# Transposes issued by ScalarE instead of SyncE, and a down weight converted one chunk a step

## The chip, the cores and the metric

The kernel runs on one NeuronCore of a Trainium2 chip. Its five engines work side by side, each through its own program, and meet at semaphores: TensorE (PE in the profile, with its weight loads PEld), VectorE (DVE), ScalarE (ACT), GpSimd (POOL) and SyncE (SP), which here only issues DMAs. The metric is device time in microseconds for one launch, the median of the runs.

## The reference

The input is x of 32 batches, 128 rows, 512 columns, a context of the same shape and 32 lengths. Two blocks follow one another, each added to its input:

```python
# attention: 8 heads on the layer-normed x, keys and values both the context, d = 16
attn = softmax(s * einsum('bhdq,bhdk->bhqk', qh, kh))        # 512 x 512 per head
x = x + einsum('bhqk,bhdk->bhdq', attn, vh)
# feed-forward: a shared expert and 8 experts, 2 of them per token (T = 4096 tokens, D = 512, F = 256)
shared = silu(h @ shared_gate_w) * (h @ shared_up_w) @ shared_down_w
top_val, top_idx = top_k(h @ router_w, 2)                    # probs = sigmoid(top_val)
expert = silu(p * h @ gate) * (p * h @ up) @ down_w[e]        # for the two experts of a token
x = x + shared + sum of the token's two experts
```

where h is the layer norm of x. Matrix products are made in split float16: a high and a low part of each operand, three products of them.

## The kernel before

The attention stage takes the first part of the program. While it runs, its engines also scale and split the gate and up weights. It is not touched by the change.

The feed-forward stage works on tiles of 128 tokens. Its shared part is a loop of `FFN_STEPS` = 41 steps (`B` = 32 tiles and `HOLD` = 9), written out for each engine in the same order, step s on every engine. In step s

- SP loads tile s + 8 of x (`load_x2`), transposes the rows of tile s + 2 (`turn_rows`), in some steps finishes the attention's last batches (`finish`, steps 1, 4, 6, 8), in even steps up to 14 loads 512 KB of the experts' down weights, and writes out the result of the shared tile j - 3;
- ACT makes `norm_rows(s + 2)` (f_xn) and `high_rows(s + 2)` (the high half in f_rows), then `silu(j)` and `high_hidden(j - 1)`;
- DVE makes the statistics of tile s + 5, the two largest router logits of tile s - 1 (`top`), in every fourth step the choices of four tiles (`choose`) or their places in the lists (`place`), the low half of the rows of tile s + 2 (`low`), and for the shared expert `hidden(j)`, `low_hidden(j - 1)` and `accumulate(j - 2)`;
- PE makes `gate_up(j)`, the router's product of tile s, every fourth step `rank`, then the transposes of hidden j - 1 and `down(j - 2)`;
- POOL makes the scales of the norms, two tiles at a time in even steps (`scale_rows`), and scatters the tokens' entries into the experts' lists in DRAM (`list_tokens`, four indirect DMAs in an even step, `list_pads`, 16 in step 8).

j is `TILE_AT[s]`: 23 of the first 32 steps have a tile of the shared expert, steps 0, 3, 7, 10, 14, 17, 21, 24 and 28 have none, and the last nine steps have one each without a router. A transposed tile has 16 increments on `xt_loaded[t % 3]`; the router of tile t and `gate_up` wait for it, and `high_rows(t + 3)` waits before it writes the same buffer of f_rows again.

The down weights of the eight experts are 16 chunks. ACT squares two chunks a step in the eight steps from `D_FROM` (`square_down`), PE sums them in step `D_STEP` = `D_FROM` + 8, DVE reads the sums in the next step, and POOL makes a scale of them (`scale_of`: nine small operations, the fifth is d_scale) and the experts' scales. From step `D_STEP` + 2 on, ACT scales chunks into d_staged (`stage_down`, which waits for the low part of the chunk two before), copies their high halves (`high_down`), and POOL subtracts (`low_part`).

When all entries are in DRAM, POOL reads the two lists back (`load_list`), DVE makes token ids of them, PE turns them in step `LIST_STEP` = 38, and POOL gathers rows of x by these ids (`gather`). Then 71 expert tiles follow, of twelve gate_up and six down matmuls each.

The order of all this is written by hand, in loops over the steps. Steps are held together by semaphores alone. The lines that the text names: L1135 the transpose, L1107 and L1146 loads and results, L1160 the down weights' load, L1222 to L1228 a scale, L1262 to L1270 the chain up to d_unscale, L1285 `low_part`, L1294 and L1304 the scatters, L1315 the list's load, L1347 a gather, L1425 `low`, L1464 to L1485 `choose`, L1492 to L1496 `place`, L1658 and L1664 `norm_rows` and `high_rows`, L1672 `silu`, L1679 `high_hidden`, L1688 `square_down`, L1697 and L1702 `stage_down` and `high_down`, L1802 the router, L1816 `gate_up`, L1836 `down`, L1847 `rank`, L1863 the totals, L1878 the turn of the list, L1893 the turn of gathered rows.

Of the kernel before, what the change touches and what calls it, by code (L numbers as in the profile page):

```python
# [29 lines left out]
F32 = mybir.dt.float32  # L30
# [55 lines left out]
def live(n, count=B):  # L86

    return 0 <= n < count if isinstance(n, int) else True
# [749 lines left out]
UNSET = -1e30  # L838
UNSET_LIMIT = -1e29
D_CHUNKS = E * FC  # L840
D_FROM = 16
D_STEP = D_FROM + D_CHUNKS // 2
LIST_STEP = B + HOLD - 3
FINISH_AT = (1, 4, 6, 8)
# [90 lines left out]
def feed_forward(nc, ctx, first, later, before, x2_dram, list_dram, down_w, out, keep):  # L935
# [64 lines left out]
    hid_t = later["hid_t"]  # L1000
    d_squares = later["d_squares"]
    d_staged = later["d_staged"]
    listed = d_staged[0:LIST_TILES].rearrange("i k (p c) -> i k p c", c=ENTRY)
    down_flat = later["down"]
    down_16 = down_flat[:, :].bitcast(F16)
    down_in = down_flat[:, :].rearrange("p (e c n) -> p e c n", e=E, c=FC)
# [114 lines left out]
    def turned(eng, j):  # L1121
        eng.wait_ge(xt_loaded[j % ROW_RING], 16 * (j // ROW_RING + 1))

    def turn_rows(sp, t):

        if t < XT_FIRST:
            sp.wait_ge(first_steps, 3 * (t + 1))
        else:
            sp.wait_ge(row_low, t - XT_FIRST + 1)
        if t == XT_FIRST:  # L1130
            sp.wait_ge(before["w_low_done"], W_CHUNKS)
            sp.wait_ge(before["o_written"], 64 * B)
        if t >= XT_RING:
            sp.wait_ge(gu_done, t - XT_RING + 1)
        sp.dma_start_transpose(out=xt_at(t), in_=rows[:, t % ROW_RING]).then_inc(xt_loaded[t % ROW_RING], 16)  # L1135

    def first_turns(sp):
        for t in range(XT_FIRST):
# [2 lines left out]
    def sync(sp):  # L1141
        finish = before["sync"](sp, {"clear_lists": clear_lists, "first_x2": first_x2, "first_turns": first_turns})

        def write_out(j):
            sp.wait_ge(acc_done, j + 1)
            sp.dma_start(out[j], x2_at(j)).then_inc(out_written[j % X_RING], 16)  # L1146

        sp.wait_ge(before["pv_done"], STEPS * B)
        for t in range(X_FIRST, X_AHEAD):
            load_x2(sp, t)  # L1150
        for s in range(FFN_STEPS):
            j = TILE_AT[s]
            if live(s + X_AHEAD):
                load_x2(sp, s + X_AHEAD)
            if live(s + ROW_AHEAD) and s + ROW_AHEAD >= XT_FIRST:
                turn_rows(sp, s + ROW_AHEAD)
            if s in FINISH_AT:
                finish(FINISH_AT.index(s))
            if s % 2 == 0 and live(s // 2, E):
                sp.dma_start(down_in[:, s // 2], down_w[s // 2].rearrange("(c p) n -> p c n", p=P))\  # L1160
                    .then_inc(down_loaded, 16)
            if j is not None and live(j - 3):
                write_out(j - 3)
        for j in range(B - 3, B):
            write_out(j)
        drain_ring(sp, out_written, B)
# [68 lines left out]
    def gpsimd(pool):  # L1235
# [73 lines left out]
        def load_list():  # L1309

            pool.wait_ge(rows_done, 1)
            pool.wait_ge(d_low_done, D_CHUNKS)
            pool.wait_ge(entry_written, 16 * (2 * E + TOP * B))
            for k in range(2):
                G.indirect_dma_start(  # L1315
                    out=listed[:, k].rearrange("i p c -> i (p c)"), out_offset=None, in_=list_dram,
                    in_offset=bass.IndirectOffsetOnAxis(ap=row_u[0:LIST_TILES, k:k + 1], axis=0))\
                    .then_inc(list_loaded, 16)
# [3 lines left out]
        for s in range(FFN_STEPS):  # L1322
            if (s + AHEAD) % 2 == 1 and live(s + AHEAD) and s + AHEAD > X_FIRST:
                scale_rows(pool, (s + AHEAD) // 2)
            if s == FINISH_AT[0] + 1:
                residual(B - 2)
            if s == FINISH_AT[1] + 1:
                residual(B - 1)
            g, r = divmod(s - GROUP - 2, GROUP)
            if 0 <= g < GROUPS_T and r in (0, 2):  # L1330
                list_tokens(g, r // 2)
            if s == 2 * GROUP:
                list_pads()
            if s == D_STEP + 1:
                scale_of()
                expert_scales()
            if s > D_STEP + 1:
                for n in itertools.islice(low_parts, 2):
                    low_part(n)
        load_list()  # L1340

        def gather(i):
            if i < G_RING:
# [304 lines left out]
    def scalar(act):  # L1648
# [93 lines left out]
        stages = iter(range(D_CHUNKS))  # L1742
        for s in range(FFN_STEPS):
            j = TILE_AT[s]
            staged = [n for n in itertools.islice(stages, 2 if s > D_STEP + 1 else 0)]
            if live(s + ROW_AHEAD) and s + ROW_AHEAD >= XT_FIRST:
                norm_rows(s + ROW_AHEAD)
            for n in staged:
                stage_down(n)
            if live(s + ROW_AHEAD) and s + ROW_AHEAD >= XT_FIRST:  # L1750
                high_rows(s + ROW_AHEAD)
            if s == LIST_STEP + 1:
                probabilities()
            if s == FFN_STEPS - 1:
                norm_gathered(0)
            if j is not None:
                silu(j)
                if live(j - 1):
                    high_hidden(j - 1)
            for n in staged:  # L1760
                high_down(n)
            if live(s - D_FROM, D_CHUNKS // 2):
                square_down(2 * (s - D_FROM))
                square_down(2 * (s - D_FROM) + 1)
# [306 lines left out]
```

## Time and profile before

| | us |
|---|---|
| median of 3 runs (lowest to highest) | 1306.63 (1303.77 to 1306.98) |
| the profiled execution | 1301.67 |
| its span, first to last instruction | 1299.2 |
| PE, POOL, ACT, DVE busy | 1153.1, 852.3, 902.1, 894.5 |
| attention, until | about 741 |
| shared tiles and routing | about 741 to 960 |
| expert tiles | about 960 to the end |

Times inside the program are microseconds from the span's start. A busy time counts the engine's own work, not its waits and not the issue of DMAs.

### The profile page before, as it was taken

What the parts mean: (1) busy time and instruction counts of PE and PEld (TensorE: products, weight loads), DVE (VectorE), ACT (ScalarE), POOL (GpSimd) and SP (SyncE); (2) the same over time, 40 slices, a digit from 0 to 9 for tenths busy, and PEclk for the clock granted to TensorE, in tenths of its full rate; (3) what the DMA queues carried; (4) which work ended last, traced back from release to release, by engine and by line L of the source; (5) the groups of instructions that cost most, each with busy time, mean ns of one, the idle gap of its engine ahead of it and who ended that gap; (6) DMA issues with size and microseconds to landing.
All of it is one profiled execution on the core that took longest, in us unless ns stands there. A gap on an engine that the chain in (4) does not pass through costs nothing.

```text
span 1299.2 us, 26973 instructions
## 1 busy us (share of the span) xinstructions
PE 1153.1 (89%) x9154; PEld 455.4 (35%) x9154; DVE 894.5 (69%) x1418; ACT 902.1 (69%) x1324; POOL 852.3 (66%) x1114
## 2 busy tenths in 40 slices
PE   2889899999999989999999876785899999999995
PEld 0222222222222222323323232342345555555553
DVE  6987899899989989999999584674643333333331
ACT  1687798799989878888888842555345655655653
POOL 6455576875699899999992347667625555555553
PEclk9998999899999999999999978897899999999998
DMA  4387665465556455656554699973136666666664
GB/s 133 105 242 240 214 171 151 135 176 155 168 141 182 138 165 145 195 146 180 159 152 133 176 259 137 184 128 67 49 116 106 117 119 114 115 112 117 123 118 67
DMA packets 163147, 190.09 MB, mean 146 GB/s; under 512 B 63742, under 2 KB 97534, under 8 KB 163016
## 3 DMA queue, kind: packets, MB, share of 16 engines
q1 hardware_dynamic: 144424, 150.65, 43.9%
q0 software_dynamic: 18592, 37.73, 16.8%
q8 instruction: 78, 1.28, 0.4%
q14 instruction: 53, 0.43, 0.1%
HBM read 109.15 MB, written 70.24 MB: 138 GB/s over the span
## 4 chain that ended last, share of the span: by engine, by line
PE 55%; DMA 11%; POOL 10%; ACT 7%; issue 7%; DVE 5%; SPq 3%; POOLq 0%; ACTq 0%; DVEq 0%
PE o_ps L765 17%; PE f_gu_ps L1905 10%; PE score_ps L746 8%; PE score_ps L727 8%; PE f_down_ps L1924 5%; DMA out_dram<-f_x,ids_all 4%; ACT probs L644 4%; POOL list_dram L1304 2%; ACT o_sb L651 2%; DVE neg_max L573 2%; PE f_gu_ps L1816 2%; DMA stack<-nm_rows 2%; DMA f_xt<-f_rows 1%; POOL list_dram L1294 1%; PE turn_ps L704 1%
## 5 line engine op out<-in xcount | busy, mean ns | idle before, releaser
L573 DVE TENSOR_REDUCE neg_max<-score_ps 128x2 f32<-128x1024 f32 x512 | 607.2, 1214 | 65.0 <-PE score_ps L727 60.4
L644 ACT ACTIVATE probs<-score_ps 128x1024 f32<-128x1024 f32 x512 | 522.0, 1023 | 95.7 <-PE score_ps L746 88.9
L765 PE MATMUL o_ps<-probs,v_t 128*32 128x256 f32 x4096 | 333.1, 397 | 18.6 <-ACT o_sb L651 16.9
L727 PE MATMUL score_ps<-stack 48*128 48x512 f16 x1024 | 205.4, 398 | 43.0 <-DMA stack<-split_dram 27.3
L746 PE MATMUL score_ps<-stack 50*128 50x512 f16 x1024 | 202.6, 392 | 5.1 <-DMA stack<-nm_rows 3.3
L1366 POOL DMA_INDIRECT out_dram<-f_x,ids_all x71 | 112.4, 1583 | 134.7 <-ACT f_x L1735 58.4
L1592 DVE SCALAR_TENSOR_TENSOR f_hid<-f_gu_ps,up_scale_all,f_gate 128x256 f32<-128x256 f32 x71 | 34.3, 484 | 208.0 <-ACT f_gate L1726 208.0
L1905 PE MATMUL f_gu_ps<-gate_up,f_xt 128*128 x636 | 145.9, 379 | 0.0
L765 PEld LDWEIGHTS o_ps<-probs,v_t 128*32 128x32 f32 x4096 | 82.9, 108 | 159.1 <-issue 151.0
L746 PEld LDWEIGHTS score_ps<-stack 50*128 50x128 f16 x1024 | 49.2, 93 | 203.6 <-issue 110.8
L1924 PE MATMUL f_down_ps<-f_down,f_hid_t 128*128 x426 | 103.4, 379 | 0.0
L727 PEld LDWEIGHTS score_ps<-stack 48*128 48x128 f16 x1024 | 51.1, 94 | 138.6 <-ACT probs L644 74.2
L1726 ACT ACTIVATE f_gate<-f_gu_ps,gate_scale_all 128x256 f32<-128x256 f32 x71 | 33.7, 475 | 87.1 <-PE f_gu_ps L1905 87.1
L1905 PEld LDWEIGHTS f_gu_ps<-gate_up,f_xt 128*128 128x128 f16 x636 | 62.2, 98 | 75.0 <-issue 0.2
L1347 POOL DMA_INDIRECT f_x_first<-x_dram,ids_all x71 | 69.3, 977 | 28.7 <-issue 18.3
L1735 ACT ACTIVATE f_x<-f_down_ps,y_scale_all 128x512 f32<-128x512 f32 x71 | 48.8, 687 | 46.6 <-PE f_down_ps L1924 45.0
L430 POOL TENSOR_SCALAR nm_scaled<-neg_max 128x16 f32<-128x16 f32 x64 | 16.5, 258 | 92.5 <-DVE neg_max L573 92.5
L1304 POOL DMA_INDIRECT list_dram<-p_entry,p_slot x64 | 64.8, 1012 | 17.8 <-issue 17.7
L1816 PE MATMUL f_gu_ps<-gate_up,f_xt 128*128 128x512 f16 x276 | 71.1, 413 | 0.0
L416 POOL TENSOR_SCALAR q_norm<-x_in,moments,q_scale 128x512 f32<-128x512 f32 x31 | 64.3, 2075 | 0.0
L1712 ACT ACTIVATE f_xn<-f_x_first,x_shift_all,x_scale_all 128x512 f32<-128x512 f32 x71 | 57.0, 803 | 4.3 <-DMA f_x_first<-x_dram,ids_all 4.0
L478 POOL TENSOR_SCALAR w_staged<-gate_up,w_scale 128x512 f32<-128x512 f32 x36 | 56.4, 1566 | 0.4 <-POOL w_unscale L469 0.2
(269 smaller groups left out, 1586.7 us busy)
## 6 DMA issues: line engine op xcount, KB each, us to landing
stack<-split_dram SPq DMA_DIRECT2D x384, 64.0 KB, 2.3
split_dram<-split_sb SPq DMA_DIRECT2D x64, 256.0 KB, 3.6
o_dram<-o_sb SPq DMA_DIRECT2D x128, 128.0 KB, 4.0
x_in<-in_x_dram SPq DMA_DIRECT2D x32, 256.0 KB, 3.6
ctx_sb<-in_ctx_dram SPq DMA_DIRECT2D x32, 256.0 KB, 3.9
gate_up<-in_L_ffn_gate_up_w_dram SPq DMA_DIRECT2D x8, 1024.0 KB, 6.4
num<-o_dram SPq DMA_DIRECT2D x32, 256.0 KB
x_again<-in_x_dram SPq DMA_DIRECT2D x32, 256.0 KB
```

The costliest lines, as they stand in the source:

```text
L416: nc.gpsimd.tensor_scalar(q_norm[:, :], x_in[:, p], moments[:, 0:1], q_scale[:, 1:2], ALU.subtract, ALU.mult).then_inc(q_normed, 1)
L573: nc.vector.tensor_reduce(neg_max[:, t % 2, pair // 2, :, column_of:column_of + 1], score_ps[:, (2 * n) % SCORE_RING], AX.X, ALU.max, nega ...
L644: nc.scalar.activation(probs[:, n % PROBS_RING], score_ps[:, slot], ACT.Exp, scale=1.0 / SCORE_SCALE)\
L727: last = nc.tensor.matmul(score_ps[:, (2 * n) % SCORE_RING, half], stack[rows, t % 2, 0, pair, g * P:(g + 1) * P], stack[rows, t % 2, 1, p ...
L746: last = nc.tensor.matmul(score_ps[:, (2 * (n + STEPS) + 1) % SCORE_RING, half], stack[rows, t % 2, 1, pair, g * P:(g + 1) * P], stack[row ...
L765: last = nc.tensor.matmul(o_ps[row:row + SLOT, cols], v_t[:, t % 2, g, 2 * pair + half, :], probs[:, n % PROBS_RING, half, q * L // 2:(q + ...
L1304: G.indirect_dma_start(out=entries, out_offset=bass.IndirectOffsetOnAxis(ap=slot[:, g, k, r:r + 1], axis=0), in_=entry[:, GROUP * g + r, k ...
L1347: G.indirect_dma_start(out=gathered_at(i), out_offset=None, in_=x_rows, in_offset=bass.IndirectOffsetOnAxis(ap=keep["ids"][:, i:i + 1], ax ...
L1366: G.indirect_dma_start(out=out_rows, out_offset=bass.IndirectOffsetOnAxis(ap=keep["ids"][:, i:i + 1], axis=0), in_=y_at(i), in_offset=None ...
L1816: last = nc.tensor.matmul(gu_ps[:, j % 2], xt_at(j)[:, x_part * DC + c], chunk_16(w16, E * DC + c, w_part), start=(x_part + w_part + c == ...
L1905: last = nc.tensor.matmul(gu_ps[:, j % 2], xt_at(j)[:, x_part * DC + c], w16[:, bass.ds(start, 2 * F)], start=(x_part + w_part + c == 0), ...
L1924: last = nc.tensor.matmul(down_ps[:, j % 2], hid_t[:, j % 2, h_part, c], down_16[:, bass.ds(start, D)], start=(h_part + w_part + c == 0), ...
```

## The change

`turn_rows` is called from ACT's program, after `silu(j)` and before `high_hidden(j - 1)`, for the tiles from 3 on; the first three stay on SP, and ACT waits for their landing once. SP's program keeps the plain transfers and loads the down weights in steps 2 to 9. `D_FROM` is 14 (so `D_STEP` is 22), and chunks are staged, copied and subtracted one a step, in steps 24 to 39. The list is read into the transposed rows' buffer instead of d_staged, in step 36 of POOL, after the step's scatters and low part, with a wait for the last three transposes instead of one for all low parts.

```diff
-D_FROM = 16
+D_FROM = 14
...
-    listed = d_staged[0:LIST_TILES].rearrange("i k (p c) -> i k p c", c=ENTRY)
+    listed = rows[0:LIST_TILES, 0:2].bitcast(F32).rearrange("i k (p c) -> i k p c", c=ENTRY)
...
-    def turn_rows(sp, t):
+    def turn_rows(eng, t):
...
         if t == XT_FIRST:
-            sp.wait_ge(before["w_low_done"], W_CHUNKS)
-            sp.wait_ge(before["o_written"], 64 * B)
+            for k in range(XT_FIRST):
+                turned(eng, k)
+            eng.wait_ge(before["w_low_done"], W_CHUNKS)
+            eng.wait_ge(before["o_written"], 64 * B)
...
-        sp.dma_start_transpose(out=xt_at(t), in_=rows[:, t % ROW_RING]).then_inc(xt_loaded[t % ROW_RING], 16)
+        eng.dma_start_transpose(out=xt_at(t), in_=rows[:, t % ROW_RING]).then_inc(xt_loaded[t % ROW_RING], 16)
...
-            if live(s + ROW_AHEAD) and s + ROW_AHEAD >= XT_FIRST:
-                turn_rows(sp, s + ROW_AHEAD)
             if s in FINISH_AT:
                 finish(FINISH_AT.index(s))
-            if s % 2 == 0 and live(s // 2, E):
-                sp.dma_start(down_in[:, s // 2], down_w[s // 2].rearrange("(c p) n -> p c n", p=P))\
+            if live(s - 2, E):
+                sp.dma_start(down_in[:, s - 2], down_w[s - 2].rearrange("(c p) n -> p c n", p=P))\
...
-            pool.wait_ge(d_low_done, D_CHUNKS)
+            for t in range(B - ROW_RING, B):
+                turned(pool, t)
...
             if s > D_STEP + 1:
-                for n in itertools.islice(low_parts, 2):
+                for n in itertools.islice(low_parts, 1):
                     low_part(n)
-        load_list()
+            if s == LIST_STEP - 2:
+                load_list()
...
-            staged = [n for n in itertools.islice(stages, 2 if s > D_STEP + 1 else 0)]
+            staged = [n for n in itertools.islice(stages, 1 if s > D_STEP + 1 else 0)]
...
                 silu(j)
-                if live(j - 1):
-                    high_hidden(j - 1)
+            if live(s + ROW_AHEAD) and s + ROW_AHEAD >= XT_FIRST:
+                turn_rows(act, s + ROW_AHEAD)
+            if j is not None and live(j - 1):
+                high_hidden(j - 1)
```

## Rows read from the trace of the kernel before

**Rows 1.** The page, the granted clock of PE in 40 slices of the span

```profile
PEclk9998999899999999999999978897899999999998
```

**Rows 2.** Stretches: length, busy PE, PEld, DVE, ACT, POOL, then PEclk, DMA share, GB/s

```profile
745.00:960.00 215.00, 159.51 (x1026) 77.19 (x1024) 127.91 (x511) 95.94 (x188) 133.99 (x174) 0.86 0.72 137
960.00:1260.00 300.00, 299.43 (x1584) 161.41 (x1583) 101.33 (x201) 176.11 (x327) 162.09 (x127) 1.00 0.64 115
813.00:862.00 49.00, 37.91 (x278) 18.30 (x278) 34.62 (x143) 29.48 (x65) 31.83 (x46) 0.90 1.11 180
```

**Rows 3.** Waits, 745 to 960: who for whom, us in total, times, longest

```profile
PE f_vals_ps L1802 <- DMA f_xt<-f_rows: 25.4, 7, 9.8
...
PE f_plan_ps L1847 <- DVE p_either L1475: 14.8, 2, 12.7
...
PE f_plan_ps L1863 <- DVE p_count L1485: 5.5, 1, 5.5
```

**Rows 4.** Timeline of PE: start, us, instruction, idle before it and releaser

```profile
770.93 0.48 PE L1802 MATMUL f_vals_ps<-router,f_xt 128*128 128x8 f16 x12 [2.82 <-DMA f_xt<-f_rows]
771.27 5.28 PE L1816 MATMUL f_gu_ps<-gate_up,f_xt 128*128 128x512 f16 x12
...
840.05 2.75 PE L1816 MATMUL f_gu_ps<-gate_up,f_xt_first 128*128 128x512 f16 x12
...
844.49 2.75 PE L1816 MATMUL f_gu_ps<-gate_up,f_xt_first 128*128 128x512 f16 x12
...
921.97 3.72 PE L1816 MATMUL f_gu_ps<-gate_up,f_xt_first 128*128 128x512 f16 x12
```

**Rows 5.** The pad scatters (durations ns, first and last start), and ACT's norm(14)

```profile
L1294 POOL DMA_INDIRECT list_dram<-p_entry,p_pad_slot x16: 954/958/1130, 785.8 to 804.9; - x16
...
807.41 0.81 ACT L1658 ACTIVATE f_xn<-f_x,f_norms 128x512 f32<-128x512 f32 x1 [8.14 <-POOL f_norms L1228]
```

**Rows 6.** Timelines of ACT (one step with squares, norm(26)) and DVE (choose)

```profile
843.39 0.38 ACT L1679 ACTIVATE f_hid_t<-f_ht_ps 128x256 f16<-128x256 f32 x1
843.67 0.62 ACT L1688 ACTIVATE f_d_squares<-f_down 128x512 bf16<-128x512 f32 x1
...
845.05 0.80 ACT L1658 ACTIVATE f_xn<-f_x_first,f_norms 128x512 f32<-128x512 f32 x1
845.88 0.63 ACT L1664 ACTIVATE f_rows<-f_xn 128x512 f16<-128x512 f32 x1
...
862.38 0.80 ACT L1658 ACTIVATE f_xn<-f_x,f_norms 128x512 f32<-128x512 f32 x1
...
846.52 0.17 DVE L1464 CAST p_which<-f_top_idx 128x8 f32<-128x8 uint32 x1
...
847.86 0.68 DVE L1425 TENSOR_TENSOR f_rows<-f_xn,f_rows 128x512 f16<-128x512 f32 x1
```

**Rows 7.** Transposes issued from 809 to 861: ns to issue, and us to landing

```profile
L1135 SPq DMA_TRANSPOSE f_xt<-f_rows x9: 1244/1702/3409, 813.8 to 853.0; - x9
...
DMA to landing us min/median/max: 3.9/7.2/12.0
```

**Rows 8.** Timelines of POOL (d_scale) and ACT (the third chunk staged)

```profile
875.32 0.20 POOL L1266 TENSOR_TENSOR d_scale<-d_tmp 128x8 f32<-128x8 f32 x1
...
887.57 0.72 ACT L1697 ACTIVATE f_d_staged<-f_down,d_scale 128x512 f32<-128x512 f32 x1 [7.79 <-POOL f_down L1285]
```

**Rows 9.** Timelines of POOL, PE and ACT around the list and the first gather

```profile
938.86 0.96 POOL L1304 DMA_INDIRECT list_dram<-p_entry,p_slot  x1 [0.30 <-issue]
...
953.28 0.97 POOL L1347 DMA_INDIRECT f_x_first<-x_dram,ids_all  x1 [7.34 <-DVE x_shift_all L1576]
...
949.35 0.28 PE L1878 MATMUL f_plan_ps<-ident,p_ids_f 71*128 71x71 f32 x1 [1.90 <-DVE p_ids_f L1569]
...
958.04 0.60 PE L1893 MATMUL f_vals_ps<-ident,f_xn 128*128 128x128 f32 x4
...
956.63 0.81 ACT L1712 ACTIVATE f_xn<-f_x_first,x_shift_all,x_scale_all 128x512 f32<-128x512 f32 x1 [1.61 <-DMA f_x_first<-x_dram,ids_all]
```

More of the change, by code:

```diff
@@ L1122, in turned @@
         eng.wait_ge(xt_loaded[j % ROW_RING], 16 * (j // ROW_RING + 1))
-    def turn_rows(sp, t):
+    def turn_rows(eng, t):
         if t < XT_FIRST:
-            sp.wait_ge(first_steps, 3 * (t + 1))
+            eng.wait_ge(first_steps, 3 * (t + 1))
         else:
-            sp.wait_ge(row_low, t - XT_FIRST + 1)
+            eng.wait_ge(row_low, t - XT_FIRST + 1)
         if t == XT_FIRST:
-            sp.wait_ge(before["w_low_done"], W_CHUNKS)
-            sp.wait_ge(before["o_written"], 64 * B)
+            for k in range(XT_FIRST):
+                turned(eng, k)
+            eng.wait_ge(before["w_low_done"], W_CHUNKS)
+            eng.wait_ge(before["o_written"], 64 * B)
         if t >= XT_RING:
-            sp.wait_ge(gu_done, t - XT_RING + 1)
-        sp.dma_start_transpose(out=xt_at(t), in_=rows[:, t % ROW_RING]).then_inc(xt_loaded[t % ROW_RING], 16)
+            eng.wait_ge(gu_done, t - XT_RING + 1)
+        eng.dma_start_transpose(out=xt_at(t), in_=rows[:, t % ROW_RING]).then_inc(xt_loaded[t % ROW_RING], 16)
     def first_turns(sp):
```

## Prediction

> **What bounds the kernel now.** I read the page's slices of the span first, and of them the granted clock of TensorE (PE): 9 tenths and more almost everywhere, 7 and 8 tenths around slices 24 to 29 [rows 1]. Something leaves PE without work there. The table by stretches says the same in microseconds: from 745 to 960 us, the shared tiles and the routing, PE is busy 159.5 of 215, and from 960 to 1260, the expert tiles, 299.4 of 300 [rows 2]. So the expert stage is bound by PE, the change does not touch it, and whatever the change does moves its start, now at 960. In the attention stage nothing is changed.
>
> In the 215 us the waits of PE tell what is missing [rows 3]: 25.4 us for DMA transposes ahead of the routers (the largest group of that kind), 14.8 for `p_either` (choose on VectorE, DVE), 5.5 for `p_count`. The rest is lost in half-clock stretches behind such waits: a gate_up of twelve matmuls takes 2.75 us, and 5.28 after an idle of 2.82 [rows 4]. A full tile step costs PE 4.44 us (844.49 - 840.05, two gate_ups without a wait between them).
>
> The question for each wait is whether anything else is late just behind it. I go by four parts of the stage. A step is one pass of the 41-step loop; "norm(t)" is ScalarE's (ACT) first operation on tile t, made in step t - 2.
>
> **Part A, up to norm(14) at 807.41.** Here lies the longest transpose wait, 9.8 us at the router of tile 11 [rows 3]. It is worth nothing. GpSimd (POOL) runs from 771 to 807 without a pause: eight token scatters, then the 16 pad scatters of step 8, which start between 785.8 and 804.9, and only then the scale of tiles 14 and 15, on which norm(14) waits 8.14 us [rows 5]. Faster transposes reach this wall earlier and wait longer. Could the wall come earlier? POOL's chain begins behind the `rden_rows` load, which SyncE (SP) issues late today because it stands behind a transpose waiting for its rows. That goes away, some 4 us. But the chain also needs DVE's moments of tile 11, and with each transpose in ACT's program the chain xn, high, low, issue becomes serial, which delays them by as much. I take 0, between -4 and +3.
>
> **Part B, norm(14) to norm(26), 807.41 to 862.38: 55.0 us now** [rows 5, 6]. The change puts a transpose on ACT in every step. The trace has its issue on SP only: 1.24 us at least, a median of 1.70 in this stretch, 3.41 at most [rows 7]. I take 1.25, as ACT's own queue holds one or two transposes and nothing else; the ends for the twelve steps are 0 (the issue fully beside ACT's own running operations) and 1.8 on average. ACT's step with squares is then a closed chain [rows 6]: high_hidden 0.28 (843.39 to 843.67), two squares 1.38 (to 845.05), xn 0.83 (to 845.88), high 0.63, DVE's low 0.69, together 1.38 with the hand-overs, issue 1.25: 5.12 us, and 4.84 in a step without a tile. Against PE's 4.44 and 0.46 this is the slower of the two. Steps 14 to 21 hold the squares, five with a tile and three without: 25.6 + 14.5 = 40.1. The four other steps (12, 13, 22, 23) cost 3.74 each, 15.0. DVE is later than ACT in some: its low_hidden, accumulate, stats and top make 2.3 us against ACT's 1.46, +0.7 in two steps; choose adds 1.34 (its first cast at 846.52, the low behind it at 847.86 [rows 6]), of which 0.85 shows, twice; place adds 1.0 once. Sum 40.1 + 15.0 + 1.4 + 1.7 + 1.0 = 59.2, so **+4.2**. The 10.3 us of transpose waits of PE in this part go, since landings of 3.9 to 12.0 us [rows 7] have two such steps of room, but ACT is late next and gives it back.
>
> **Part C, norm(26) to gate_up of step 33, 862.38 to 921.97: 59.6 us now** [rows 4, 6]**.** Here the conversion of `down` two chunks a step makes ACT wait for POOL's low parts, 7.79 us at 887.57 [rows 8], DVE's low waits behind ACT, choose behind that, and PE behind choose: 12.7 for `p_either` and 5.5 for `p_count`, the two other entries of [rows 3]. With one chunk a step: d_scale comes from POOL behind the scale, four scatters and five small operations of steps 22 and 23, about 3.8 us into step 24, where ACT wants it after 0.8: a wait of 3.0. Count from d_scale. What POOL has to do up to the first low part is unchanged: the rest of the chain, a scale, four scatters and one low part, 12.05 us in the trace (875.52, the end of the operation that starts at 875.32, to 887.57 [rows 8]). But ACT asks for chunk 2 a step later, at 9.5 instead of 4.3, so 2.6 are left of 7.8. ACT's step is hid 0.28, xn 0.83, stage 0.62, high and low 1.38, issue 1.25, high_down 0.53: 4.9. Step 28 starts at 3.8 + 2 x 4.9 + 2.6 + 4.9 = 21.1, choose there lets PE go at 24.0, and four tile steps of PE with 0.8 for the last choose follow: 42.6 after d_scale, 46.4 after norm(26). **-13.2.** Bounds: -18.2 (both waits gone, nothing in their place) less 4 us of half clock, so -22; and -6, if POOL's scatters of steps 26 and 28 keep ACT waiting as now.
>
> **Part D, step 33 to the first expert tile, 38.0 us now.** Two things get later. The second half of the last scatters (step 36 of POOL) now stands behind low part 11, which needs ACT's high_down of step 35: 2.45 us after gate_up of step 35. Four scatters follow, of which the last starts 4.0 later, and from the start of the last scatter to PE's turn of the list the trace has 10.5 (938.86 to 949.35) [rows 9]: 16.95 in all. PE is there after three tile steps of 4.1 (4.44 without the router), 12.3. The wait is 4.65 in place of 2.05: +2.6. An idle of that size had a half clock behind it (2.82 did, 1.90 did not [rows 4, 9]): +2.5. And low parts 13 to 15 now stand ahead of the gathers. The last needs high_down of step 39, so the first gather can start at about 956.7 on today's scale, not at 953.28 [rows 9]; its 3.35 us to xn (956.63) and xn's 0.8 end at 960.9, and PE turned these rows at 958.04: +2.9. **+8.0**, between +3 and +11. The list load itself no longer waits for all low parts, which is worth nothing: it waited last for the landing of the scatters.
>
> The earlier `down` loads (steps 2 to 9) and the list in `rows` cost nothing: the loads end before the squares, and the last transposes landed long before the list load.
>
> **Sum:** 0 + 4.2 - 13.2 + 8.0 = -1.0 us. The profiled execution took 1301.67 (span 1299.2), 5 us under the median 1306.63 of the runs, so profiled 1300.7, and **1305.6** for the median.
>
> **A rule weighed against the change.** In the trace transposes take 3.9 to 12.0 us to land while the engines' share is 1.11 in that stretch [rows 2, 7]. The Trainium skill (DMA: Bandwidth & Descriptors, Issuing engines are not separate DMA queues) says that DMAs from several engines share the same 16 engines and that a second issuer saves only issue time. By that rule landings stay as they are and the sum above stays too, as it needs only landings under 10 us; the fast rival below loses its ground.
>
> **Rivals.** (1) *ACT has room after all* (chance 0.30). The issue runs while the engine still works on silu and high_hidden (0.47 and 0.38), so a step with squares is 4.3 us, and landings drop to 3.9 us, the least of part B. Part B becomes 55 - 8 = 47, the sum -8 - 13.2 + 8.0 = -13.2: 1293.4. For it: PE's duty is low there, and SP no longer orders transposes behind 256 KB copies. Against it: the issue is a wait for DVE's low in ACT's own program, with nothing of ACT's queued ahead of it that could cover it.
> (2) *The issue on ACT is as long as on SP* (0.22). Backed-up transposes took up to 3.41 us to issue, with a mean near 1.8 from 809 to 861 [rows 7]. Now SP runs ahead with copies, and each such stall holds xn, high and silu. 12 steps x 0.55 = 6.6 more in part B, 2 in part C: 1314. It decides from a mean issue of about 1.6 us.
> (3) *Converting one chunk a step does not lift the wait* (0.08): POOL stays the pace of part C, -6 in place of -13.2 and some clock: 1315.
>
> **Chances.** Forecast 0.36, of it 0.22 within 0.3% (about what can be told from no change, 3.9 us), 0.05 under, 0.09 over; rival 1 0.30, 0.29 under; rival 2 0.22, of it 0.19 over; rival 3 0.08 over; 0.04 for anything else, even. Faster 0.36, same 0.27, slower 0.37. The forecast alone has 1297 to 1314 (bounds of the parts, not all at one end); with the rivals the range is 1290 to 1320.
>
> **What would show it.** Right: ACT's issue line near 1.25 us, 29 times; in part B PE waits for transposes nearly gone, but norm(14) to norm(26) 57 to 61 us, with ACT the engine that does not wait; norm(14) within 4 us of 807; the wait for `p_either` near tile 28 under 5 us; PE's wait for the list 4 to 5 us and a new one near 3 us at the first turn of gathered rows. Wrong: part B under 52 us (rival 1), issues above 1.6 us (rival 2), a wait of ACT for low parts above 5 us (rival 3), or an expert stage that takes another time than now.

## The result and the profile after

The changed kernel takes 1318.43 us (median of 4 runs, 1315.41 to 1323.45) against 1306.81 (1303.77 to 1307.04) of the kernel before beside it: a ratio of 1.0105, with a 95% interval of 1.0076 to 1.0135. It is slower by 1%; 1305.6 was forecast. The profiled execution took 1315.41 us, its span 1313.6.

The four parts of the prediction, cut at the same instructions in both traces (attention's last product, norm(14), norm(26), gate_up of step 33, first expert gate_up). Columns: stretch, its length, busy PE, PEld, DVE, ACT, POOL with their counts, granted clock, DMA share, GB/s. Before:

```profile
740.35:807.41 67.06, 48.18 (x352) 23.38 (x345) 38.53 (x167) 23.22 (x39) 35.93 (x48) 0.82 1.08 210
807.41:862.38 54.97, 41.56 (x309) 20.02 (x306) 38.91 (x160) 33.91 (x75) 36.45 (x52) 0.91 1.03 168
862.38:921.97 59.59, 38.40 (x242) 18.47 (x243) 27.44 (x117) 29.68 (x55) 42.07 (x54) 0.79 0.30 65
921.97:959.99 38.02, 36.01 (x174) 17.64 (x172) 23.04 (x68) 13.25 (x26) 19.53 (x21) 0.97 0.28 87
```

After:

```profile
743.26:818.12 74.86, 46.66 (x346) 22.47 (x339) 38.83 (x167) 23.00 (x39) 35.29 (x48) 0.79 1.00 209
818.12:882.01 63.89, 44.88 (x307) 21.58 (x306) 37.99 (x160) 33.95 (x75) 36.22 (x53) 0.87 0.73 125
882.01:929.03 47.02, 36.19 (x253) 17.79 (x252) 28.30 (x116) 24.11 (x46) 36.12 (x48) 0.89 0.33 78
929.03:974.66 45.63, 38.21 (x173) 18.08 (x172) 23.25 (x68) 18.34 (x36) 25.17 (x26) 0.93 0.23 75
```

| part | before | forecast | after |
|---|---|---|---|
| A, to norm(14) | 67.1 | +0 | +7.8 |
| B, to norm(26) | 55.0 | +4.2 | +8.9 |
| C, to gate_up of step 33 | 59.6 | -13.2 | -12.6 |
| D, to the first expert tile | 38.0 | +8.0 | +7.6 |

In A and B the busy times of DVE, ACT and POOL are those of before to within 1 us; what has grown is idle time. The expert stage has 338.9 us (974.66 to 1313.6), 339.2 before. Attention's end lies 2.9 us later; it is the same program, and over the experiments below that point fell anywhere between 740.4 and 746.9, so I count this as spread between executions. The sum: 2.9 + 7.8 + 8.9 - 12.6 + 7.6 - 0.3 = 14.3, the difference of the spans (14.4) but for rounding. The medians differ by less, 11.6 us, so the parts say where the time went and not to the microsecond how much.

**Part A.** ACT at its start (start, us, instruction, idle before it and what ended it; ACTq is ACT's sequencer issuing a DMA):

```profile
744.20 0.80 ACT L1660 ACTIVATE f_xn<-f_x_first,f_norms 128x512 f32<-128x512 f32 x1
...
746.98 0.47 ACT L1674 ACTIVATE f_gate<-f_gu_ps,p_shared_scale 128x256 f32<-128x256 f32 x1
752.56 1.92 ACTq L1137 DMA_TRANSPOSE f_xt<-f_rows  x1
754.59 0.81 ACT L1660 ACTIVATE f_xn<-f_x_first,f_norms 128x512 f32<-128x512 f32 x1 [7.13 <-issue]
...
756.82 2.15 ACTq L1137 DMA_TRANSPOSE f_xt<-f_rows  x1
759.02 0.38 ACT L1681 ACTIVATE f_hid_t<-f_ht_ps 128x256 f16<-128x256 f32 x1 [2.59 <-issue]
```

and DVE beside it:

```profile
750.80 0.69 DVE L1385 BATCH_NORM_STATS2 f_stats<-f_x 128x6 f32<-128x512 f32 x1 [13.81 <-DMA f_x<-x_dram]
...
751.87 0.66 DVE L1427 TENSOR_TENSOR f_rows<-f_xn,f_rows 128x512 f16<-128x512 f32 x1
```

The same wait of DVE stood in the kernel before, and ACT did not stand behind it:

```profile
746.52 0.70 DVE L1383 BATCH_NORM_STATS2 f_stats<-f_x 128x6 f32<-128x512 f32 x1 [12.88 <-DMA f_x<-x_dram]
```

ACT reaches its first transpose, of tile 3, with nothing left to do. The low half of these rows is DVE's, and DVE stands at the statistics of tile 6 until a load of x lands. So ACT, too, now waits for that load: 7.13 us idle, 1.92 of them the issue, and norm(4) starts 11.3 us after attention's last product, where before it was 4.1. From there every step holds an issue of 1.25 to 3.4 us. The scales on POOL show what it does to the end of the part:

```profile
779.47 0.19 POOL L1222 TENSOR_SCALAR f_base<-f_moments 128x2 f32<-128x2 f32 x1 [6.29 <-DVE f_moments L1391]
...
789.58 0.19 POOL L1222 TENSOR_SCALAR f_base<-f_moments 128x2 f32<-128x2 f32 x1 [2.97 <-DVE f_moments L1391]
...
796.37 0.96 POOL L1294 DMA_INDIRECT list_dram<-p_entry,p_pad_slot  x1 [0.30 <-issue]
...
818.12 0.81 ACT L1660 ACTIVATE f_xn<-f_x,f_norms 128x512 f32<-128x512 f32 x1 [6.66 <-POOL f_norms L1228]
```

Before, POOL waited for the moments at neither of these two scales, and the pads began at 785.79 [rows 5]: 45.4 us after attention's last product, and 53.1 now. Ahead of the first of the two, POOL waits for the `rden_rows` load in both kernels. Before, and then now:

```profile
768.30 1.27 POOL L443 TENSOR_TENSOR num<-num,rden_rows 128x512 f32<-128x512 f32 x1 [8.34 <-DMA rden_rows<-rden_dram]
```

```profile
770.52 1.26 POOL L443 TENSOR_TENSOR num<-num,rden_rows 128x512 f32<-128x512 f32 x1 [3.66 <-DMA rden_rows<-rden_dram]
```

From attention's last product this operation starts 0.7 us sooner than before (27.3 for 28.0), where the prediction hoped for some 4. DVE's moments of tile 11, which the first of the two scales needs, start 36.0 us after it (779.22) for 26.4 before (766.70, 4.3 ahead of the scale at 770.99): that is the room which they had and have lost. Four issues stand on the chain that ended last in this part (the `--critical` view, ACT's queue alone):

```profile
767.16 1.20 ACTq L1137
774.74 1.25 ACTq L1137
779.26 1.35 ACTq L1137
783.89 3.16 ACTq L1137
```

**Part B.** One step with squares of the changed kernel, first ACT, then DVE:

```profile
851.95 1.25 ACTq L1137 DMA_TRANSPOSE f_xt<-f_rows  x1
853.30 0.39 ACT L1681 ACTIVATE f_hid_t<-f_ht_ps 128x256 f16<-128x256 f32 x1 [1.74 <-issue]
853.58 0.62 ACT L1690 ACTIVATE f_d_squares<-f_down 128x512 bf16<-128x512 f32 x1
...
854.95 0.80 ACT L1660 ACTIVATE f_xn<-f_x_first,f_norms 128x512 f32<-128x512 f32 x1
855.78 0.63 ACT L1666 ACTIVATE f_rows<-f_xn 128x512 f16<-128x512 f32 x1
...
857.17 1.25 ACTq L1137 DMA_TRANSPOSE f_xt<-f_rows  x1
```

```profile
851.22 0.69 DVE L1427 TENSOR_TENSOR f_rows<-f_xn,f_rows 128x512 f16<-128x512 f32 x1 [3.02 <-ACT f_rows L1666]
...
853.72 0.42 DVE L1451 TENSOR_TENSOR f_hid_t<-f_ht_ps,f_hid_t 128x256 f16<-128x256 f32 x1 [1.29 <-ACT f_hid_t L1681]
854.06 0.74 DVE L1456 SCALAR_TENSOR_TENSOR f_x<-f_down_ps,p_shared_scale,f_x 128x512 f32<-128x512 f32 x1
```

From issue to issue it is 5.22 us, and 5.12 was forecast. But there are two rings, not one. ACT's goes issue, high_hidden, squares, xn, high, low. DVE's goes low, *issue*, high_hidden, low_hidden, accumulate, stats, top, low, as high_hidden stands behind the issue in ACT's program and DVE's low_hidden behind high_hidden (its wait of 1.29 above). In a step with choose or place, DVE's ring is the longer. A step with choose, which holds the part's longest issue:

```profile
863.15 2.49 ACTq L1137 DMA_TRANSPOSE f_xt<-f_rows  x1
865.74 0.38 ACT L1681 ACTIVATE f_hid_t<-f_ht_ps 128x256 f16<-128x256 f32 x1 [3.75 <-issue]
...
869.92 1.25 ACTq L1137 DMA_TRANSPOSE f_xt<-f_rows  x1
```

There are 12 issues in this part, with a median of 1.25 us and the one of 2.49 as the longest. PE still waits 7.0 us for transposes ahead of the router's products, 5.5 of them at one, where the prediction had these waits nearly gone.

**The transfers.** The transposes' 7.61 MB have their own queue (q10) now, and landed in part B in 4.6 to 7.0 us, median 5.4; before it was 3.9 to 12.0, median 7.2 [rows 7]. In part A they landed in 4.5 to 11.1. The sum had assumed that shorter landings buy nothing, and the part is longer with them. The Trainium skill (DMA: Bandwidth & Descriptors, Issuing engines are not separate DMA queues) has it that engines' DMAs share the same 16 DMA engines; the 11.1 us landing from a queue with nothing else in it agrees, and so does e3_paced below.

**Parts C and D** came out near the forecast: ACT's wait for the third chunk's low part, 7.79 us before [rows 8], is 2.29, and PE waits longer for the list and for the first gathered rows, where [rows 9] has 1.90 and nothing:

```profile
896.46 0.72 ACT L1699 ACTIVATE f_d_staged<-f_down,d_scale 128x512 f32<-128x512 f32 x1 [2.29 <-POOL f_down L1285]
```

```profile
958.08 0.38 PE L1882 MATMUL f_plan_ps<-ident,p_ids_f 71*128 71x71 f32 x1 [3.25 <-DVE p_ids_f L1571]
...
972.66 0.66 PE L1897 MATMUL f_vals_ps<-ident,f_xn 128*128 128x128 f32 x4 [2.92 <-ACT f_xn L1714]
```

### The profile page after: what moved, and what is told of

Read it like the earlier page. It is cut to its first block, busy times and chain, and to the rows that moved or that the text cites. A ratio compares the mean times of both kernels' runs of the same rounds, so it can differ in the third digit from the quotient of the medians.

```text
span 1313.6 us, 26976 instructions
## 1 busy us (share of the span) xinstructions
PE 1155.3 (88%) x9154; PEld 455.4 (35%) x9154; DVE 894.6 (68%) x1418; ACT 901.4 (69%) x1324; POOL 852.6 (65%) x1114
## 3 DMA queue, kind: packets, MB, share of 16 engines
q10 hardware_dynamic: 30624, 7.61, 3.9%
q8 instruction: 79, 1.29, 0.4%
## 4 chain that ended last, share of the span: by engine, by line
PE 54%; DMA 10%; POOL 9%; ACT 8%; issue 7%; DVE 6%; SPq 4%; ACTq 2%; POOLq 0%; DVEq 0%
PE o_ps L765 16%; PE f_gu_ps L1909 10%; PE score_ps L746 8%; PE score_ps L727 8%; PE f_down_ps L1928 5%; DMA out_dram<-f_x,ids_all 4%; ACT probs L644 4%; DVE neg_max L573 2%; ACT o_sb L651 2%; SPq L263 2%; PE f_gu_ps L1820 2%; ACTq L1137 1%; DMA f_xt<-f_rows 1%; POOL list_dram L1294 1%; POOL list_dram L1304 1%
## 5 line engine op out<-in xcount | busy, mean ns | idle before, releaser
L1349 POOL DMA_INDIRECT f_x_first<-x_dram,ids_all x71 | 69.5, 979 | 21.5 <-issue 18.3
L1737 ACT ACTIVATE f_x<-f_down_ps,y_scale_all 128x512 f32<-128x512 f32 x71 | 48.8, 687 | 46.7 <-PE f_down_ps L1928 45.0
L1681 ACT ACTIVATE f_hid_t<-f_ht_ps 128x256 f16<-128x256 f32 x103 | 39.1, 379 | 52.8 <-issue 29.1
L1451 DVE TENSOR_TENSOR f_hid_t<-f_ht_ps,f_hid_t 128x256 f16<-128x256 f32 x103 | 42.9, 417 | 36.1 <-ACT f_hid_t L1681 34.8
```

The costliest lines, as they stand in the source:

```text
L1349: G.indirect_dma_start(out=gathered_at(i), out_offset=None, in_=x_rows, in_offset=bass.IndirectOffsetOnAxis(ap=keep["ids"][:, i:i + 1], ax ...
```

## The experiments

All ratios are against the kernel before, run on the same chip beside them, with 95% intervals. The parts are those of one profiled execution of each kernel; the same part of kernels that do not differ in it varied by some 2 us, so differences of parts under 2 us are not read.

| kernel | ratio (95%) | A | B | C | D |
|---|---|---|---|---|---|
| before | 1 | 67.1 | 55.0 | 59.6 | 38.0 |
| the change | 1.0105 (1.0076-1.0135) | 74.9 | 63.9 | 47.0 | 45.6 |
| e1_turns | 1.0176 (1.0156-1.0196) | 74.4 | 68.7 | 62.8 | 37.5 |
| e2_chunks | 0.9921 (0.9901-0.9941) | 67.6 | 48.8 | 46.8 | 46.1 |
| e3_paced | 1.0132 (1.0108-1.0156) | 79.9 | 68.6 | 47.2 | 45.1 |
| e4_late | 1.0037 (1.0017-1.0056) | 74.5 | 56.0 | 48.7 | 45.7 |
| e5_wait | 0.9961 (0.9942-0.9979) | 68.4 | 50.1 | 49.3 | 45.7 |
| e6_end | 1.0008 (0.9984-1.0032) | 72.9 | 52.8 | 47.6 | 46.0 |
| e7_tail | 0.9883 (0.9858-0.9908) | 68.8 | 50.3 | 45.3 | 36.9 |
| e8_loads | 0.9969 (0.9950-0.9988) | 69.4 | 56.3 | 59.6 | 36.9 |
| e10_first | 1.0047 (1.0022-1.0071) | 69.5 | 65.9 | 46.9 | 45.8 |
| e11_pads | 0.9854 (0.9810-0.9898) | 58.6 | 56.0 | 46.0 | 37.2 |
| e12_from12 | 0.9861 (0.9821-0.9901) | 68.8 | 53.4 | 45.2 | 37.0 |
| e13_both | 1.0016 (0.9993-1.0040) | 69.0 | 56.1 | 48.7 | 45.7 |

### The two halves: e1_turns and e2_chunks

e1_turns is the kernel before with this alone:

```diff
-                turn_rows(sp, s + ROW_AHEAD)
...
                 silu(j)
+            if live(s + ROW_AHEAD) and s + ROW_AHEAD >= XT_FIRST:
+                turn_rows(act, s + ROW_AHEAD)
```

> The kernel before with the transposes moved to ScalarE alone; down weights loaded in even steps, squares from step 16, two chunks a step and the list as before. If the parts add, part A is 5 to 8 us longer than before and part B 5 to 9, part C (two chunks a step) no more than 3 shorter because ScalarE arrives later at the same wait for GpSimd: 1317 to 1322 us. Rival: the earlier down loads of the full change are what made part A late; then A is within 3 us of before here and the kernel takes 1311 to 1314.

e2_chunks is the full change with `turn_rows(act, ...)` taken out and `turn_rows(sp, ...)` back in SP's step.

> The full change with its transposes left on SyncE, where they were; one chunk a step, early down loads and the list in the rows' buffer stay. If the parts add, C is 13 us shorter than before and D 8 longer, A and B as before: 1301 to 1303 us. Rival: the earlier down loads alone lengthen A by some 5 us, as they share the DMA engines with the transposes: 1306 to 1308. Second rival: B needs the squares' new place and gains or loses by it up to 3 us either way.

The parts add: 1.0176 + 0.9921 - 1 = 1.0097, and the change has 1.0105. The two halves have opposite signs: the conversion and the list gain 0.8%, the transposes on ACT cost 1.8% either way round. A is late in e1_turns, without the early down loads, and on time in e2_chunks, with them; so its 7 us are the transposes'. In e1_turns the time was beyond the expected range (its median 1331.51, for 1317 to 1322): B grew by 13.8 for 5 to 9, and C, which was to be up to 3 shorter, is 3.2 longer. In e2_chunks B is 6.2 shorter, where the forecast saw nothing to gain:

```profile
811.26:860.03 48.77, 40.54 (x302) 19.76 (x300) 38.32 (x160) 33.76 (x75) 33.96 (x50) 0.93 1.02 159
```

So the transposes cost B 63.9 - 48.8 = 15.1 us (13.8 in e1_turns), not the +4.2 that the forecast booked as the part's whole change.

### Traffic or program order: e3_paced

```diff
+            if live(s + ROW_AHEAD) and s + ROW_AHEAD >= XT_FIRST:
+                sp.wait_ge(row_low, s + ROW_AHEAD - XT_FIRST + 1)
             if s in FINISH_AT:
```

> The full change, with one wait added in SyncE's program: at the place where the transpose of tile s + 2 stood it waits for its low half, so that loads and copies go out no earlier than before. Theory of order (SyncE runs ahead and its copies delay the transposes): the 8.7 and 11.1 us landings in part A fall under 7 us, A is 67 to 70 us instead of 75.1 and the kernel takes 1310 to 1313. Theory of the chain (ScalarE's own xn, high, wait for low, issue delays the moments that GpSimd's scales need): A stays at 73 to 76 and the kernel at 1317 to 1320.

The theory of order fell, and A did not stay where its rival had it either: it is 79.9 us. With SP held until the same low half, its copies and ACT's transposes start together, and the issues grow:

```profile
788.00 8.57 ACTq L1137 DMA_TRANSPOSE f_xt<-f_rows  x1
796.82 0.38 ACT L1683 ACTIVATE f_hid_t<-f_ht_ps 128x256 f16<-128x256 f32 x1 [9.17 <-PE f_ht_ps L1832]
...
808.56 7.49 ACTq L1137 DMA_TRANSPOSE f_xt_first<-f_rows  x1
816.15 0.81 ACT L1662 ACTIVATE f_xn<-f_x,f_norms 128x512 f32<-128x512 f32 x1 [9.56 <-issue]
```

ACT computes nothing during either. The first cost little by itself, as high_hidden also waited for PE, and PE for an earlier transpose (8.50 us, until 795.64); the second holds the next norm. The longest issue in A of the change was 3.43. Here the pads began 49.9 us after attention's last product, sooner than the change's 53.1, but norm(14) starts 8.5 us after its scale is ready: in this kernel it is not the pads that set the end of A. Rival 2's mechanism, a long issue while SP sends copies, exists. That the change meets it only in small doses because SP runs ahead and has its copies out first is my reading, and no run shows it by itself. e3_paced decides between neither of its two theories for part A; the next two sections do more.

### Where in ACT's step: e4_late, e5_wait, e6_end

e4_late moves the call behind `high_hidden` and `high_down`, ahead of the squares; e6_end behind the squares. e5_wait is e2_chunks with the wait alone on ACT:

```diff
                 silu(j)
+            if live(s + ROW_AHEAD) and s + ROW_AHEAD >= XT_FIRST:
+                act.wait_ge(row_low, s + ROW_AHEAD - XT_FIRST + 1)
             if j is not None and live(j - 1):
                 high_hidden(j - 1)
```

> The full change with each transpose issued at the end of ScalarE's step, after high_hidden and high_down and ahead of the squares, instead of after silu. If ScalarE's wait for the low half costs time in its chain, high_hidden's 0.38 us and the hand-over now cover it, and part B is 12 x 0.4 = 5 us shorter: 1313 us. Rival: the issue itself (1.25 us) is the cost, and the transpose only leaves later: 1318 or up to 3 more, with the longer waits for transposes in part A, where high_hidden waits up to 5 us for TensorE and holds the transpose.

> The kernel of e2_chunks (transposes on SyncE), in which ScalarE, though it issues nothing, waits for the low half of the rows where the full change has its transpose, ahead of high_hidden. It splits the full change's price over e2_chunks, 21.2 us (A 7, B 15), into wait and issue. If the issue's 1.25 us in the ring low, issue, high_hidden, low_hidden, stats, top, low is what costs: part B within 3 us of e2_chunks' 48.8, part A at most 3 longer, the kernel at 1297 to 1302. If tying ScalarE to VectorE by the wait is what costs: B 55 to 60 and 1308 to 1314.

> The full change with each transpose as the last of ScalarE's step, behind the squares too, where the low half is long written: the issue's time without a wait, and out of VectorE's ring. If the place ahead of high_hidden is what costs in part B: B 52 to 56 us (e4_late 56.0), the kernel 1308 to 1312. If ScalarE's own length (the issue's 1.25 us beside its other work) is the bound, as the prediction had it, B is 57 to 60 wherever the issue stands. Transposes leave 1.4 us later than in e4_late in the steps with squares, so PE's waits for them may grow by up to 3 us.

Over e2_chunks' 48.8 in part B: the wait alone costs 1.3 us (no more than parts vary by themselves, and within the range for the issue as the cost; the ratio, 0.9961 against 0.9921, puts it at 5 us in all), the issue without a wait and out of DVE's ring 4.0, with the wait but behind high_hidden 7.3, and wait and issue ahead of high_hidden 15.1. So neither is the price by itself: 1.3 and 4.0 make 5.3. The rest comes with the issue that stands between DVE's low and ACT's high_hidden: 63.9 - 56.0 = 7.9 us go by moving one call behind one instruction (no chunk is staged in B, so that high_down stands in none of its steps), where 5 were expected. That B is only 52.8 in e6_end speaks against ACT's mere length as the bound (57 to 60 expected for that). Its ACT rows show how the issue is cheaper there:

```profile
840.18 0.63 ACT L1690 ACTIVATE f_d_squares<-f_down 128x512 bf16<-128x512 f32 x1
840.25 1.25 ACTq L1137 DMA_TRANSPOSE f_xt<-f_rows  x1
840.72 0.19 ACT L1690 ACTIVATION_READ_ACCUMULATOR f_d_squares<-f_down 128x1 f32 x1
841.60 0.81 ACT L1660 ACTIVATE f_xn<-f_x,f_norms 128x512 f32<-128x512 f32 x1 [0.69 <-issue]
```

The issue begins while the engine is still at the square ahead of it, and ACT's idle is 0.69 us of the 1.25. In the change the engine had run empty at the wait for the low half beforehand: the same idle is 1.74, as shown for part B, 0.39 of the wait and the whole issue behind it. In part A neither place helps as much: 74.5 in e4_late and 72.9 in e6_end, for 74.9.

### The start of part A: e10_first and e13_both

```diff
+            if XT_FIRST <= s + ROW_AHEAD < ACT_FROM:          # SyncE; ACT_FROM = 7
+                turn_rows(sp, s + ROW_AHEAD)
...
-            if live(s + ROW_AHEAD) and s + ROW_AHEAD >= XT_FIRST:
+            if live(s + ROW_AHEAD) and s + ROW_AHEAD >= ACT_FROM:
                 turn_rows(act, s + ROW_AHEAD)
```

> The full change, but SyncE still issues the transposes of tiles 3 to 6, and ScalarE those from 7 on (it waits once for the landing of 4, 5 and 6). In the full change ScalarE sits 7.1 us at the transpose of tile 3, because the low half stands in VectorE's program behind a load of x, and norm(4) starts 11.3 us after attention's last product instead of 4.1. Theory of the start (that stall and the issues of the first steps are what part A loses): A is 68 to 70 us here, the kernel 1311 to 1314. Theory of the steady ring (each of the eleven issues in part A adds about 0.7): A is 72 to 74, the kernel 1315 to 1318.

A is 69.5, and norm(4) is back at 4.1 us after attention's last product, as before. ACT still issues seven of the part's eleven transposes, so the theory of the steady ring, by which they add 0.7 us each, does not stand, and A is in the range of the theory of the start. By the ratio, 1.0047 against 1.0105, the kernel gives back 7.6 us (its median was 1315.18 beside 1309.21 of before, just over the range).

But the stall at the first transpose is not the cause by itself either. e5_wait has it too, as ACT waits there for the same low half:

```profile
751.40 0.81 ACT L1660 ACTIVATE f_xn<-f_x_first,f_norms 128x512 f32<-128x512 f32 x1 [3.96 <-DVE f_rows L1427]
```

That is 8.2 us after attention's last product, not 4.1, and yet A is 68.4, 0.8 over e2_chunks. So in part A the stall without any issue costs 0.8, the seven later issues without the stall 1.9 (neither more than parts vary by themselves), and all eleven issues with it 7.3. Three of the four issues on the change's chain are of tiles 7 to 9, which ACT issues in e10_first as well; but there, as before, POOL waits for no moments at its third and fourth scale. The likely reading is that the room in front of these scales takes up either loss and not both together. Whether the first four issues would cost A as much without the stall was not tried.

e13_both adds e4_late's order:

> e10_first and e4_late in one kernel: SyncE issues the transposes of tiles 3 to 6, ScalarE those from 7 on, at the end of its step and not ahead of high_hidden. If the full change's loss lies in two places, the start (e10_first won 0.0058 of the ratio, some 7.6 us) and VectorE's ring in part B (e4_late won 0.0068, some 9 us), the gains add: A 68 to 70, B 56 to 58, a ratio of 0.995 to 1.000. If both removed the same wait, one of them is spent: A or B stays near the full change, ratio 1.002 to 1.006.

Both parts keep their gain (69.0 and 56.1, next to 69.5 and 56.0), so by the parts the two losses are separate. The ratio, 1.0016, is above the range for that and just under the range for one shared wait, and its interval (0.9993 to 1.0040) reaches into both; the total shows less than the parts' sum.

### Part D, and a faster kernel: e7_tail

```diff
+            if s == LIST_STEP - 3:
+                list_tokens(GROUPS_T - 1, 1)        # no longer in step 36
...
         for i in range(G_RING - 1):
             gather(i)
+            if i == 1:
+                for n in low_parts:                 # 14 and 15
+                    low_part(n)
```

> The kernel of e2_chunks with two changes in GpSimd's program: the second half of the last scatters in step 35 instead of 36, and the low parts 14 and 15 behind the second gather instead of ahead of the first. The two causes of part D's extra 8 us by the prediction: PE's wait for the list falls from 3.5 us to 1 to 2, and no half clock follows; its wait of 2.96 us at the first turn of gathered rows goes. D is 38 to 41 us instead of 46.1 and the kernel 1289 to 1293. Rival: the gathers are bound by the list's ids alone, and the waits only change places: D 44 to 46.

The two waits of PE in e2_chunks, then the same place in e7_tail:

```profile
936.10 0.36 PE L1880 MATMUL f_plan_ps<-ident,p_ids_f 71*128 71x71 f32 x1 [3.51 <-DVE p_ids_f L1571]
...
949.41 0.76 PE L1895 MATMUL f_vals_ps<-ident,f_xn 128*128 128x128 f32 x4 [2.96 <-ACT f_xn L1714]
```

```profile
932.57 0.28 PE L1885 MATMUL f_plan_ps<-ident,p_ids_f 71*128 71x71 f32 x1 [0.48 <-DVE p_ids_f L1576]
...
941.25 0.60 PE L1900 MATMUL f_vals_ps<-ident,f_xn 128*128 128x128 f32 x4
943.20 2.10 PE L1912 MATMUL f_gu_ps<-gate_up,f_xt 128*128 x9
```

The wait for the list is 0.48 in place of 3.51, the other is gone, and the clock granted in D is 1.00 (0.93 in e2_chunks). D is 36.9: 9.2 us shorter than in e2_chunks, a little past the range. The kernel is 1.2% faster than before, and no other kernel here can be told to be faster than it.

### What the forecast had at nothing: e8_loads, e11_pads, e12_from12

e8_loads changes in the kernel before only the steps of the down loads (`s - 2` for `s // 2`). e11_pads is e7_tail with two pad scatters a step in steps 8 to 15; e12_from12 is e7_tail with `D_FROM = 12`.

> The kernel before with the down weights loaded in steps 2 to 9 instead of the even steps up to 14, nothing else. The prediction put this at nothing: 1306 to 1309. Rival: the 6 us that part B is shorter in e2_chunks than before (48.8 against 55.0) come from the DMA engines, free of these loads in steps 10 to 14; then B is 49 to 52 here and the kernel 1301 to 1304. Second rival: they come from the squares' place, and the loads, packed into part A, lengthen A by 3 to 5: 1310.

> The kernel of e7_tail, with the 16 pad scatters two a step in GpSimd's steps 8 to 15 instead of all in step 8. ScalarE's norm(14) waits 8 us for the scale behind them in every kernel so far. If that wall sets the end of part A: norm(14) 5 to 8 us earlier, of which part B gives back half, as GpSimd's pads stand there now and the transposes are as slow as before: 1284 to 1286 us. If TensorE's own waits for transposes set the pace: A is shorter, B longer by the same, 1288 to 1291.

> The kernel of e7_tail with D_FROM 12 in place of 14: squares in steps 12 to 19, one chunk a step in steps 22 to 37. The move from 16 to 14 came with 6 us in parts B and C that the prediction had not in its sum. If that came from ScalarE's squares out of the steps in which it waits for nothing, two steps more give 1 to 4 us: 1285 to 1288. Rival: the conversion then lies two steps more beside the routers, where VectorE and GpSimd have least room, and it takes 0 to 4 more: 1289 to 1293.

e8_loads: a ratio of 0.9969, in the range of its rival, but B has 56.3 us, where that rival wanted 49 to 52, and no other part is shorter either, except D by 1.1. Its profiled execution (1305.89) is the slowest of its twelve and that of before (1301.67) a fast one, so the parts do not show where the 0.3% comes from. It is more than the forecast's nothing, and the early loads alone are not what shortens B in e2_chunks. e12_from12 (0.9861) cannot be told from e7_tail (0.9883); its B is 3.1 longer. What gives e2_chunks its 6 us in B, the squares' place in steps 14 to 21 or the chunks' place after it, is not settled.

e11_pads takes the wall of pads away: norm(14) comes 58.6 us after attention's last product, 10.3 sooner than in e7_tail, with no wait for POOL:

```profile
801.61 0.80 ACT L1666 ACTIVATE f_xn<-f_x,f_norms 128x512 f32<-128x512 f32 x1
```

B gives back 5.7 of it, and the four parts together are 3.6 us shorter than e7_tail's. The forecast did not follow the wall's own 8.14 us of [rows 5] any further. Whether the whole kernel gains is not shown: its median of 1290.04 lies in the range of the rival (1288 to 1291), its ratio of 0.9854 is lower than e7_tail's, and the intervals overlap widely.

## Why the prediction was wrong

- **A, taken as 0 (-4 to +3), was +7.8: the step that failed most.** The prediction let two things cancel: the serial chain xn, high, low, issue, which delays the moments of tile 11, and a `rden_rows` load some 4 us sooner. POOL's operation behind that load came 0.7 us sooner, those moments 9.6 us later, and POOL waited 6.29 us for them and 2.97 at the next scale, where it had waited for none. The wall of pads did not stand still: it began 53.1 us after attention's last product for 45.4. The chain was priced in a steady step and not in the first one, where low(3) stands behind DVE's wait of 12.88 us for a load and ACT's whole program now stands behind low(3). e10_first puts four transposes back on SP, and A is 69.5; e5_wait keeps the wait and has no issues on ACT, and A is 68.4. So the loss belongs to the issues and the late start together; that they took up the room in front of POOL's scales is the reading that fits the waits.
- **B, +4.2, was +8.9: the closed chain was right in a plain step, the size in the others was not.** A step with squares took 5.2 us, as worked out, and the issue was 1.25 us in most steps as taken. The mis-sized term is what the other steps add to ACT's bare chain. The sum had 40.1 for the eight steps with squares and 15.0 for the four others, and 4.1 on top, on the ground that DVE is merely later in some. Norm to norm the eight took 45.1 and the four 18.8: 8.8 on top. For one, the issue stands in DVE's ring as well. The step with choose at 863.15 shows it: its issue of 2.49 us holds high_hidden, for which DVE waits 2.53, and to the next issue it takes 6.77 us, against 5.22 in a plain step. Some of it is PE's and not DVE's: in the part's last step ACT's silu waits 2.40 us for a gate_up that ran in part at half clock (4.06 us for 2.75). e4_late takes the issue out of DVE's ring and B is 56.0. The signs "waits for transposes nearly gone" and "ACT the engine that does not wait" did not hold: 7.0 us of the former are left of 11.9, and ACT's silu waited 3.0 us for PE in two steps. The transposes' true price in B, 15.1 us by e2_chunks, was half hidden by 6.2 that the other half of the change gained, and for which the sum had no term.
- **C, -13.2, was -12.6.** The wait for d_scale was 1.89 for 3.0, that for the low part 2.29 for 2.6, and choose let PE go 24.0 us after d_scale, as worked out. PE had waited 6.24 us by then (until 908.70), so the sign "under 5 us near tile 28" did not hold.
- **D, +8.0, was +7.6.** Waits of 3.25 for 4.65 and 2.92 for 2.9, and a half-clock stretch behind the list's turn (gate_up 4.04 us for 2.75). e7_tail took both waits away and D came to 36.9.
- **Rivals.** Rival 1 (ACT has room) rested on an issue that runs beside ACT's own work. It does (e6_end), but not behind a wait that has first emptied ACT. Rival 2 gave 1314, nearest to the result, but for part B, where it set its mark at 1.6 us for a mean issue: there it was 1.35. In A, where it had nothing, it was 1.94, and the issue of 3.16 us stands on that part's chain. Rival 3 is out. The span grew by 14.4 us where the sum had -1.0. Of these 15.4 us the two mis-sized terms, 7.8 and 4.7, make 12.5; the other 2.9 are attention's later end, in which the two kernels do not differ.

## What to carry to other kernels

A DMA put on a computing engine brings its wait along, and everything behind it in that engine's program waits too: price wait and issue together, in the first steps, where data is late, and not only in the steady one, and ask how much room the engines behind have for both (the wait alone, and seven issues without the stall, each cost part A under 2 us; all of it cost 7.3). Then look for what another engine needs from just behind the issue: the issue belongs behind that instruction, where the other engine's ring does not pass through it (7.9 us here). And judge a change's halves apart: here one gained 0.8% and one lost 1.8%, and the first with its own two side costs repaired (two changes of order in POOL's program) makes a kernel 1.2% faster than before.

## What was not expected of the hardware

- The issue of a transpose took 1.25 us at least on ACT, as on SP (1.24), but 8.57 us on ACT in e3_paced, where SP issued a copy of 256 KB, 512 KB of weights, a result and a load of x between 788.00 and 791.27, in the same microseconds. What holds it was not tried by itself.
- An issue begins while ACT's engine is still at the operation ahead of it (840.25 against a square from 840.18), so it cost 0.69 of its 1.25 us behind work (e6_end), and all of it behind a wait (the change, part B).
- The same attention program ended between 740.4 and 746.9 us in the profiled executions of this study, more than most of the parts' differences that the forecast weighed.
